# Projections and routed experts of a macaron layer: fp32 products replaced by three fp32r terms

## What was changed

Every fp32 product of the projections (q, k, v) and of the routed experts is replaced by products of fp32r parts. A value is split into a high part (rounded to fp32r) and a low part (the rest). The projections and the first routed product add three terms: high x high, high x low, low x high. The second routed product takes 112 of its 176 inner columns in three terms; the other 64 are stacked, high parts in partitions 0 to 63 and low parts in 64 to 127, and multiplied in two passes with the high weights and the low weights, each held twice: five passes in all. ScalarE makes the high parts while it copies out of PSUM, VectorE subtracts them to make the low parts. ScalarE applies SiLU a second time to the 64 columns that are held twice.

The weights are split on the chip too. Those of the projections are loaded and split ahead of the first stage. Those of the first routed product are loaded in 32 pieces and split within the stage of the shared expert, in both layers; those of the second are loaded and split in a stage of its own between dispatch and experts, in which the last two groups are also scattered and the padding rows are written. The rows of the first six groups are given up at that border. In the routed stage there are 6 row buffers, 3 result buffers and 12 places for indices instead of 8, 4 and 16; TensorE works on the hidden values of a tile two steps after its rows instead of three, and on its result three steps after instead of four.

```diff
-        xT = sb("xT", [P, 2, KD, GTOK])
+        xT, xT_lo = sb("xT", [P, 2, KD, GTOK], F32R), sb("xT_lo", [P, 2, KD, GTOK], F32R)
...
                     g = 2 * u + p
+                    if live(g, GROUPS):
+                        dve.wait_ge(xT_ready, g + 1)
+                        nc.vector.tensor_tensor(xT_lo[:, p], ps_xT[:, :, :], xT[:, p].bitcast(F32), ALU.subtract
+                                                ).then_inc(xT_lo_ready, 1)
                     if live(g + 1, GROUPS):
...
@@ -400,8 +404,6 @@
                 def step(u, p):
                     g = 2 * u + p
                     if live(g, GROUPS):
-                        if some(g - 1):
-                            act.wait_ge(v_made, g - 1)
                         act.wait_ge(xT_made, g + 1)
...
                     if live(g, GROUPS):
                         pe.wait_ge(xn_ready, g + 1)
                         if some(g):
-                            pe.wait_ge(xT_ready, g)
+                            pe.wait_ge(xT_lo_ready, g)
                         for j in range(GT):
                             for k in range(KD):
...
                     if live(g - 1, GROUPS):
                         h, q = g - 1, 1 - p
-                        pe.wait_ge(xT_ready, h + 1)
+                        pe.wait_ge(xT_lo_ready, h + 1)
+                        terms = [(k, part, x) for k in range(KD) for part, x in ((0, xT), (1, xT), (0, xT_lo))]
                         for i, (w, m) in enumerate(units):
                             if some(4 * (h - 1) + i + 1):
                                 pe.wait_ge(low_ready, 4 * (h - 1) + i + 1)
-                            for k in range(KD):
-                                last = nc.tensor.matmul(ps_qk[:, w, m, :], (wq, wk)[w][:, k, m * P:(m + 1) * P],
-                                                        xT[:, q, k, :], start=(k == 0), stop=(k == KD - 1))
+                            for n, (k, part, x) in enumerate(terms):
+                                last = nc.tensor.matmul(ps_qk[:, w, m, :], (wq, wk)[w][part][:, k, m * P:(m + 1) * P],
+                                                        x[:, q, k, :], start=(n == 0), stop=(n == len(terms) - 1))
                             last.then_inc(qk_made, 1)
                         if some(h):
                             pe.wait_ge(v_ready, h)
                         for j in range(GT):
-                            for k in range(KD):
-                                last = nc.tensor.matmul(ps_v[:, j, :], xT[:, q, k, j * P:(j + 1) * P],
-                                                        wv[:, k, :], start=(k == 0), stop=(k == KD - 1))
+                            for n, (k, part, x) in enumerate(terms):
+                                last = nc.tensor.matmul(ps_v[:, j, :], x[:, q, k, j * P:(j + 1) * P],
+                                                        wv[part][:, k, :], start=(n == 0), stop=(n == len(terms) - 1))
                         last.then_inc(v_made, 1)
...
+LATE_GROUPS = 2
+ROWS_AHEAD, Y_WAYS, DESTS = 6, 3, 12
+REGISTERS = 12
+FIRST_PIECE = 4
...
+    def __init__(self, nc, sem, name, sb, late_rows, slot_i, x_slots):
+        self.nc, self.x_slots, self.slot_i = nc, x_slots, slot_i
+        self.early_rows, self.late_rows = sb("early_rows", [P, GROUPS - LATE_GROUPS, GT, ROW]), late_rows
...
-    def send(self, pool):
-
-        for g in range(GROUPS):
+    def rows(self, g):
+
+        return self.early_rows[:, g] if g < GROUPS - LATE_GROUPS else self.late_rows[:, g - GROUPS + LATE_GROUPS]
+
+    def send(self, pool, groups):
+
+        for g in groups:
...
-                        in_=self.rows[:, g, j, :], in_offset=None
+                        in_=self.rows(g)[:, j, :], in_offset=None
                         ).then_inc(self.scattered[j], 16)
+
+    def wait_sent(self, pool, groups):
+
         for j in range(GT):
-            pool.wait_ge(self.scattered[j], 16 * TOP_K * GROUPS)
...
-                for to, of in weights:
-                    sp.dma_start(to, of).then_inc(weights_loaded, 16)
-                sp.dma_start(dispatch.x_slots[EXPERTS * CAP:, :], inp["spare_rows"]).then_inc(padded, 16)
-                sp.wait_ge(tables_ready, 1)
-                for first in range(0, EXPERTS, REGISTERS):
-                    _, starts = nc.values_load_multi_w_load_instructions(
-                        pad_start[0:1, first:first + REGISTERS], engines=[mybir.EngineType.SP], min_val=0,
-                        max_val=EXPERTS * CAP - P,
-                        skip_runtime_bounds_check_because="a count of at most TOKENS beyond the start of an expert's CAP rows")
-                    for n, start in enumerate(starts):
-                        sp.dma_start(dispatch.x_slots[bass.ds(start, P), :],
-                                     inp["pad_rows"][(first + n) * P:(first + n + 1) * P, :]).then_inc(padded, 16)
-                if weights:
-                    sp.wait_ge(weights_loaded, 16 * len(weights))
-                sp.wait_ge(padded, 16 * (EXPERTS + 1))
+                for n, (e, k) in enumerate(pieces):
+                    if n >= len(raw_loaded):
+                        sp.wait_ge(w13_hi_ready, n - len(raw_loaded) + 1)
+                    sp.dma_start(w13[1][:, k, e, :].bitcast(F32), inp["w13"][k * P:(k + 1) * P, e * 2 * HID:(e + 1) * 2 * HID]
+                                 ).then_inc(raw_loaded[n % len(raw_loaded)], 16)
...
             @block.gpsimd
             def _(pool):
-                dispatch.send(pool)
+                dispatch.send(pool, range(GROUPS - LATE_GROUPS))
+                dispatch.wait_sent(pool, GROUPS - LATE_GROUPS)
...
+                    if live(s - FIRST_PIECE, len(pieces)):
+                        n = s - FIRST_PIECE
+                        e, k = pieces[n]
+                        act.wait_ge(raw_loaded[n % len(raw_loaded)], 16 * (n // len(raw_loaded) + 1))
+                        nc.scalar.copy(w13[0][:, k, e, :], w13[1][:, k, e, :].bitcast(F32)).then_inc(w13_hi_ready, 1)
...
@@ -1003,6 +1012,13 @@
                         dve.wait_ge(y_made, n + 1)
                         xt = X[:, n, :]
                         vec.tensor_tensor(xt, xt, ps_y[n % 2][:, 0:DIM], ALU.add).then_inc(y_ready, 1)
+                    if live(s - FIRST_PIECE - 2, len(pieces)):
+                        n = s - FIRST_PIECE - 2
+                        e, k = pieces[n]
+                        dve.wait_ge(w13_hi_ready, n + 1)
+                        low = w13[1][:, k, e, :]
+                        vec.tensor_tensor(low, low.bitcast(F32), w13[0][:, k, e, :].bitcast(F32), ALU.subtract
+                                          ).then_inc(w13_lo_ready, 1)
                     if s % GT == 2 and live(s // GT - 1, GROUPS):
                         choose(s // GT - 1)
 
...
+def split_second_and_pad(nc, sem, name, inp, w2, dispatch, pad_start):
+
+    pairs = EXPERTS // 2
+    loaded = [sem(f"{name}_loaded{n}") for n in range(pairs)]
+    hi_ready, padded = sem(name + "_hi_ready"), sem(name + "_padded")
+    with nc.Block() as block:
+        @block.sync
+        def _(sp):
+            of = inp["w2"].rearrange("p (e n) -> p e n", e=EXPERTS)
+            for n in range(pairs):
+                e = slice(2 * n, 2 * n + 2)
+                for rows, k, rows_of in ((slice(0, P), 0, slice(0, P)), (slice(0, HB), 1, slice(HA, HID)), (slice(HB, P), 1, slice(HA, HID))):
+                    sp.dma_start(w2[1][rows, k, e, :].bitcast(F32), of[rows_of, e, :]).then_inc(loaded[n], 16)
+            sp.dma_start(dispatch.x_slots[EXPERTS * CAP:, :], inp["spare_rows"]).then_inc(padded, 16)
+            _, starts = nc.values_load_multi_w_load_instructions(
+                pad_start[0:1, 0:EXPERTS], engines=[mybir.EngineType.SP], min_val=0, max_val=EXPERTS * CAP - P,
+                skip_runtime_bounds_check_because="a count of at most TOKENS beyond the start of an expert's CAP rows")
+            for n, start in enumerate(starts):
+                sp.dma_start(dispatch.x_slots[bass.ds(start, P), :],
+                             inp["pad_rows"][n * P:(n + 1) * P, :]).then_inc(padded, 16)
+            sp.wait_ge(padded, 16 * (EXPERTS + 1))
+
+        @block.scalar
+        def _(act):
+            for n in range(pairs):
+                act.wait_ge(loaded[n], 16 * 3)
+                for e in (2 * n, 2 * n + 1):
+                    nc.scalar.copy(w2[0][:, :, e, :], w2[1][:, :, e, :].bitcast(F32)).then_inc(hi_ready, 1)
+
+        @block.vector
+        def _(dve):
+            for e in range(EXPERTS):
+                dve.wait_ge(hi_ready, e + 1)
+                low = w2[1][:, :, e, :]
+                nc.vector.tensor_tensor(low, low.bitcast(F32), w2[0][:, :, e, :].bitcast(F32), ALU.subtract)
+
+        @block.gpsimd
+        def _(pool):
+            dispatch.send(pool, range(GROUPS - LATE_GROUPS, GROUPS))
+            dispatch.wait_sent(pool, GROUPS)
...
-        rows = [spare[:, n // GT, n % GT, 0:DIM] for n in range(ROWS_AHEAD)]
```

(175 more changed lines are left out.)

80 lines of the change are left out of this document (24 added, 56 removed).

## The program it belongs to

```python
# x: 4 x 1024 tokens of 256, float32
def attention(x, Wq, Wk, Wv, Wo):                       # 16 heads of 16
    q, k, v = (einsum('btc,oc->bto', x, W) for W in (Wq, Wk, Wv))
    scores = q @ k.T * scale                            # per head, causal
    w = relu(scores + 0.1); w = w / (w.sum(-1) + 1e-6)
    return (w @ v) @ Wo.T

def experts(x):                                         # 16 routed experts, 4 for each token
    weights, indices = top_k(sigmoid(x @ gate_w.T) + gate_b, 4)
    weights = weights / weights.sum(-1)
    shared = silu(x @ w1_shared) * (x @ w3_shared) @ w2_shared
    h = silu((x @ w1_routed[e]) * (x @ w3_routed[e]))   # 256 -> 176, for the 4 chosen experts e
    return shared + sum(weights[e] * (h @ w2_routed[e]))

x = x + 0.5 * lora_ffn(ln(x)); x = x + attention(ln(x)); x = x + 0.5 * lora_ffn(ln(x))
x = x + 0.5 * experts(ln(x)); x = x + smear(ln(x)); x = x + 0.5 * experts(ln(x))
```

## Where the time went without the edit

| what | us |
|---|---|
| median of 3 runs | 2069.45 |
| the profiled execution's own time | 2068.58 |
| its span in the profile | 2066.4 |
| window 109 to 209 (projections): TensorE busy, granted clock | 93.22, 0.94 |
| window 610 to 818 (first layer, shared expert and dispatch): TensorE, VectorE, GpSimd busy | 91.00, 88.81, 127.46 |
| window 818 to 1180 (first layer, routed experts): TensorE, VectorE, ScalarE, GpSimd busy | 359.56, 153.86, 133.93, 133.97 |
| window 1420 to 1618 (second layer, shared expert and dispatch): TensorE, GpSimd busy | 93.58, 129.66 |
| window 1618 to 1980 (second layer, routed experts): TensorE busy | 348.31 |

### Its profile

One profiled execution on the slowest core, in us unless ns is written; L12 is line 12 of the kernel. 1 busy time (PEld: TensorE's weight loads), 2 busy tenths in 40 slices (PEclk: granted clock), 3 DMA queues, 4 the chain that ended last, 5 costly groups with the idle time before them and its releaser, 6 DMA issues. The chain is left out here.

```text
span 2066.4 us, 34252 instructions
## 1 busy us (share of the span) xinstructions
PE 1584.0 (77%) x8512; PEld 1062.2 (51%) x8513; DVE 1103.6 (53%) x2998; ACT 661.3 (32%) x1438; POOL 768.6 (37%) x951
## 2 busy tenths in 40 slices
PE   4989999999788801999999908797810999999900
PEld 4855333336676600777777604455610677777700
DVE  5743677774666720444444468866640344444467
ACT  1133566663114500333333302124410333333300
POOL 0000343442003775333333464302776233333343
PEclk9989999999898955999999958899965999999955
DMA  3037444440007242333333252202242433333256
GB/s 114 1 125 210 114 92 94 96 85 1 1 17 265 109 148 99 108 105 106 104 105 104 79 186 82 81 0 99 109 146 100 111 106 105 104 104 104 84 196 223
DMA packets 157678, 218.18 MB, mean 106 GB/s; under 512 B 64610, under 2 KB 114114, under 8 KB 156098
## 3 DMA queue, kind: packets, MB, share of 16 engines
q1 hardware_dynamic: 126034, 138.62, 24.2%
q0 software_dynamic: 26112, 73.44, 9.6%
q10 hardware_dynamic: 5456, 5.25, 0.7%
HBM read 122.82 MB, written 103.28 MB: 109 GB/s over the span
## 5 line engine op out<-in xcount | busy, mean ns | idle before, releaser
L1136 POOL DMA_INDIRECT y_rows<-moe_rows,work x288 | 278.0, 965 | 474.7 <-DVE moe_rows L1190 468.4
L1221 PE MATMUL moe_routed_ps_h<-w,moe_routed_xT 128*128 x1152 | 393.0, 464 | 0.0
L827 POOL DMA_INDIRECT x_slots<-moe_rows,moe_slot_i x256 | 255.2, 997 | 310.7 <-DVE moe_slot_i L977 233.3
L1175 DVE COPY moe_routed_hT<-moe_routed_ps_t 88x256 f32<-88x256 f32 x288 | 121.2, 421 | 354.8 <-PE moe_routed_ps_t L1230 354.8
L1239 PE MATMUL moe_routed_ps_y<-w,moe_routed_hT 88*128 x1152 | 296.2, 379 | 0.0
L1212 PE MATMUL moe_routed_ps_x<-ident,moe_rows 128*128 128x128 f32 x576 | 112.9, 277 | 184.4 <-DMA moe_rows<-x_slots 183.3
L1150 ACT COPY moe_routed_xT<-moe_routed_ps_x 128x256 f32<-128x256 f32 x288 | 107.3, 372 | 391.3 <-PE moe_routed_ps_x L1212 391.2
L1221 PEld LDWEIGHTS moe_routed_ps_h<-w,moe_routed_xT 128*128 128x128 f32 x1152 | 197.9, 192 | 62.5 <-issue 2.0
L603 DVE TENSOR_SCALAR at_w<-at_s 128x1024 f32<-128x1024 f32 x144 | 174.9, 1223 | 66.0 <-PE at_s L622 65.3
L1239 PEld LDWEIGHTS moe_routed_ps_y<-w,moe_routed_hT 88*128 88x128 f32 x1152 | 195.5, 190 | 16.1 <-issue 0.5
L1212 PEld LDWEIGHTS moe_routed_ps_x<-ident,moe_rows 128*128 128x128 f32 x576 | 80.9, 144 | 220.1 <-DMA moe_rows<-x_slots 184.3
(11 more groups left out here) (190 smaller groups left out, 2214.8 us busy)
## 6 DMA issues: line engine op xcount, KB each, us to landing
moe_rows<-x_slots SPq DMA_DIRECT2D x288, 128.0 KB, 2.1
parts<-pr_parts SPq DMA_DIRECT2D x16, 1024.0 KB, 6.0
sm_sm_combine_rows<-y_rows SPq DMA_DIRECT2D x32, 512.0 KB, 5.9
combine_rows<-y_rows SPq DMA_DIRECT2D x32, 512.0 KB, 6.8
Q<-parts SPq DMA_DIRECT2D x96, 64.0 KB, 2.6
K<-parts SPq DMA_DIRECT2D x96, 64.0 KB, 3.3
at_Q<-parts SPq DMA_DIRECT2D x96, 64.0 KB, 2.5
at_K<-parts SPq DMA_DIRECT2D x96, 64.0 KB, 3.3
```

Of the source, the lines that this page charges most:

```text
L827: self.nc.gpsimd.indirect_dma_start(out=self.x_slots[:, :], out_offset=bass.IndirectOffsetOnAxis(ap=self.slot_i[:, g, j, k:k + 1], axis=0) ...
L1136: nc.gpsimd.indirect_dma_start(out=y_dram[:, :], out_offset=bass.IndirectOffsetOnAxis(ap=dest[i % DESTS], axis=0), in_=y[i % Y_WAYS], in_o ...
L1175: nc.vector.tensor_copy(hT[q][:, :, :], ps_t[q][0:HK, 0:2 * P].rearrange("p (k t) -> p k t", k=2)).then_inc(hT_ready, 1)
L1221: last = nc.tensor.matmul(ps_h[q][:, 0:2 * HID], xT[q][:, k, :], of_expert(w13, k, expert), start=(k == 0), stop=(k == KD - 1))
```

## A guess before measuring

The prediction took the 288 routed-expert tiles, bound by TensorE, to decide: 2069 - 150 (routed experts) - 14 (projections) + 16 (cut dispatch), about 1922 us, between 1875 and 1990; faster by over 0.2% was given 0.93.

## On the chip

Change in run time: -4.6%.

The changed kernel takes 1973.05 us (median of 4 runs, 1971.23 to 1974.22) against 2069.09 us of the kernel before (median of 4 runs in all): a ratio of 0.9536, 95% interval 0.9519 to 0.9552. It is 96 us faster, where about 147 were forecast.

What follows compares the result with a forecast made beforehand.

Steps and rivals of the forecast that it cites:

- The cause of the gain: Routed experts: 288 tiles bound by TensorE at 2.49 us each; fp32r at 0.42 ns a column instead of 1.69 shortens them.
- The rival: Routed tiles: eleven fp32r weight loads of 193 ns do not hide; tile 2.56 us, kernel near 2090 us; slower given 0.05.
- The length of the tile: Routed experts: 1.85 us of TensorE work a tile, taken as 1.97 us because ScalarE and VectorE make the step tighter.
- 150 us that the prediction counted for the routed experts: Routed experts: 288 tiles, each 0.52 us shorter, save 150 us.
- The cost of the cut dispatch: Dispatch: a barrier, with second weights and padding loaded after it, costs 8 us per layer, +16 in all.
- splitting the weights hides below GpSimd's scatters: Dispatch: GpSimd's scatters take 161 us per layer and end about 70 us after VectorE, so splitting routed weights costs nothing.
- The projections: Projections: 10.4 us per token group falls to 7.7; eight groups save 21 us, 14 kept because stores of the parts press.
- the prediction's three terms: Whole kernel: routed experts save 150 us, projections save 14, the cut dispatch adds 16.

## Afterwards

### Why the prediction was right, and where its sum was off

The forecast was 1922 us, in a range of 1875 to 1990; 1973.05 were measured, a gain of 96 us where 147 were forecast.

**The cause of the gain was right.** TensorE bounded the 288 routed tiles, and fewer passes shortened them: the tile fell from 2.49 to 2.00 us, and the two routed stages by 58.6 and 57.8 us. With plain fp32 products put back into the changed kernel, and nothing else undone, the tile was 2.49 us again and the kernel took 2087.57 us, 114.5 more. The prediction took 1.69 ns a column before and one TensorE cycle, 0.42 ns, for an fp32r pass. Measured from start to start were 0.16 us for 352 columns, 0.12 for 256 and, in the projections, 0.23 for 512: about 0.46 ns a column, a tenth more than a cycle. The Trainium skill, "FP8 and Floating Point Precision", section "TensorE Precision Notes", says that true fp32 takes four passes through the array; the traces agree roughly, with 1.69 against 0.46 ns.

**The rival did not come.** It was that the fp32r products' weight loads, with records of 193 ns, do not hide, which would have made a tile about 2.56 us long. Products start 0.12 us apart although the load of each is a record of 0.19 us, so the loads overlap the products ahead of them.

**The length of the tile, 1.97 us against 2.00, was met partly by luck.** The prediction added up 1.85 us of TensorE's work and put 0.12 on top because ScalarE and VectorE have more to do for each tile. TensorE has no gap within a tile, so it did not wait for them: the work itself takes 2.00 us, because eleven products at 0.46 ns a column are about 0.15 us longer than at one cycle. The margin covered another term's error.

**The stage is more than its tiles.** The missed term: TensorE reads the expert numbers of the next tiles into registers, 16 at a time ahead of each twelfth tile, and then stands still for 1.00 us, which makes that tile 1.17 us longer. With one number used for the whole stage the gaps vanished, the tile stayed at 2.00 us, and the kernel took 1943.69 us, 29 less. Of the 150 us that the prediction counted for the routed experts 116 arrived; the reads took about 28 of the other 34, and the rest roughly fits the 0.03 us by which each tile was longer. The prediction does not count the reads. They were easy to miss: the kernel before read 19 numbers for every 16 tiles, and its timeline shows no gap there, only a tile of about 2.74 us instead of 2.49 at a read. With the fp32 products put back the same reads hid again (0.1 us of gap in 285 us, against 11.1). That the fp32r products uncover them is thereby shown; what it is in TensorE that lets it work through a read with fp32 products and not with fp32r ones is not. Halving the number of reads with each nearly twice as long changed nothing (1974.32 us): the stall grew from 1.00 to 1.76 us with the numbers read, and what was still gained, about 6 us, went to four stretches behind such a read in which the granted clock was 0.50, 1.2 GHz. Twelve more numbers added 0.76 us of stall, 63 ns each, for reads from an on-chip tile. The Trainium skill, "Runtime: NRT & Kernel Launch", section "Instruction fetch mechanics", gives about 200 ns for each register loaded from HBM, the chip's main memory; no run here shows such a load.

**The cost of the cut dispatch came out at twice what was allowed.** The change cuts the dispatch in two blocks, with a wait for all scatters and a barrier between them. The prediction allowed 8 us per layer for this border, the weights and the padding; it was 16.3 and 17.0. Its argument that splitting the weights hides below GpSimd's scatters held as far as VectorE goes: it was done with the first weights and the tables at 729.7 us and then idle until 780.5, while GpSimd scattered until 817. What did not hide is the border itself: GpSimd, the engine that bounds this stage, has to see its scatters land, pass the barrier and start again, 11.53 us from scatter to scatter instead of 1.27. How these 11.53 us divide was not looked into. In the kernel before, this cut alone cost 24 us for the two layers (2091.43 against 2067.79) and showed the same gap of 10.57 us idle. The other 9 us fit the scatters, which took 1043 and 1037 ns instead of 997 while weights were loaded and split; that was not isolated.

**The smaller terms.** The projections saved 13.0 us where 14 were forecast, but not for the reason given. The prediction reckoned 21 us of TensorE's time and held back 7 because the stores of the parts would press. TensorE's busy time there fell only from 93.21 to 77.08 us, 16.1, because an fp32r product of 512 columns takes 0.23 us and not the 0.21 of one cycle a column; its idle time grew by 3.1 us. So most of the 7 us was the products' own length, and whether stores have a part in the 3.1 was not tried. Not in the sum were 3.6 us at the start, where the weights to be split now come ahead of the tokens, and 2.8 us saved after the last scatter; neither was looked into.

Together: 34 us from the routed experts, 17 from the dispatch and 3 from the rest separate the 148 us of the prediction's three terms from the 94 of the traces.

### What to carry to other kernels

When the engine that bounds a stage gets faster, look for work in that engine's own program that has hidden so far, register reads above all: they left no gap in the timeline before, and here they took back 28 us from a gain that ended at 96. Look for them in the distances between the starts of like work, where a read of the kernel before shows as a tile about 0.25 us longer. A border between two blocks made the engine that bounds both of them stand still, here for 10.57 us, so a stage should be cut where that engine has nothing to do. And a product that is cut into more instructions with fewer passes should be priced by the distance between the starts of its records, not by their length.

### What the runs showed of the hardware

- An fp32r product of 128 by 128 weights starts 0.16 us after the one ahead of it at 352 columns, 0.12 us at 256 and 0.23 us at 512 (in the projections), at a granted clock of 1.00, with a new weight load for each: about 0.46 ns a column. The load's own record, 0.19 us, does not add to it.
- Reading 16 numbers into TensorE's registers left it idle for 1.00 us as a rule, 28 numbers for 1.76 us, when its products were in fp32r; with the fp32 products put back the same reads of 16 numbers left 0.1 us of idle time in 285 us.
- After four of the ten idle times of the longer kind the granted clock was 0.50 (1.2 GHz) for a stretch, and fp32r products of 352 columns started 0.29 us apart; in the routed stages with the shorter kind it stayed at 1.00 behind every read.
- A wait of GpSimd for its last scatters with a barrier behind it left it idle for 10.57 us, with weights loaded and split in the block behind it and in the kernel before with its dispatch cut in the same way, where that block holds nothing but scatters.
